# q split and split of the units' maxima on GpSimd, keys of the next batch projected from unit 0 on, GELU at other places of the plan

### What does this kernel compute?

```python
x = x + self_attention(layernorm(x))          # 2 heads, causal
Q = split_heads(layernorm(x) @ Wq + bq)       # (4, 16, 256, 8)
K = split_heads(ctx_1024 @ Wk + bk)           # (4, 16, 1601, 8)
V = split_heads(ctx_1024 @ Wv + bv)
attn = softmax(einsum('bhqd,bhkd->bhqk', Q, K) / sqrt(8), axis=-1)
x = x + einsum('bhqk,bhkd->bhqd', attn, V).merge_heads() @ Wo + bo
h = gelu(layernorm(x) @ W1.T + scale * (xn @ m1.T) + b1)   # m1, m2 from 16 tokens of the batch
x = x + h @ W2.T + scale * (h @ m2.T) + b2
```

### Which lines change?

The split of each unit's maxima goes from VectorE to GpSimd, and so does that of the queries in batches 1 to 3. In SIDE the keys of the next batch (`K0` to `K3`) are projected from step 9 of unit 0 to step 3 of unit 1 (before: steps 2 to 9 of unit 1), and their stores come earlier in the list. The GELU of the batch before (`h0`, `h1`) goes from step 11 of unit 2 to step 3 of unit 3. The last batch, which prepares no other, gets a list of its own, SIDE_LAST, with GELU in unit 1 at step 10. At the start, the value projections of batch 0 are put between the maxima of unit 0, and the keys and queries of units 1 to 3 are loaded ahead of all values. COUNT and AHEAD are set anew.

```diff
--- before.py
+++ after.py
@@ -121,31 +121,37 @@
 
 SIDE = {
     (3, 0): [("ctx", 2)],
-    (3, 1): [("prep", "ln1", 2)], (3, 4): [("prep", "xT", 2)], (3, 5): [("post", "out", -1)],
-    (3, 7): [("prep", "qk", 2)], (3, 9): [("prep", "qks", 2)],
+    (3, 1): [("prep", "ln1", 2)], (3, 3): [("post", "h0", -1), ("post", "h1", -1)], (3, 4): [("prep", "xT", 2)],
+    (3, 7): [("prep", "qk", 2)], (3, 8): [("post", "out", -1)], (3, 9): [("prep", "qks", 2)],
     (0, 1): [("prep", "e0", 1), ("prep", "e1", 1)], (0, 4): [("prep", "soft", 1)], (0, 5): [("prep", "v", 1)],
     (0, 6): [("prep", "pn", 1), ("post", "OT", -1)], (0, 8): [("post", "Wo", -1)],
-    (0, 9): [("prep", "pT0", 1), ("prep", "pT1", 1)], (0, 11): [("prep", "av", 1)], (0, 12): [("post", "ln3", -1)],
-    (1, 0): [("prep", "wo", 1)], (1, 1): [("post", "x3T", -1)], (1, 2): [("prep", "K0", 1)],
-    (1, 3): [("prep", "ln2", 1)], (1, 4): [("prep", "K1", 1)], (1, 5): [("prep", "x2T", 1)],
-    (1, 7): [("prep", "q", 1)], (1, 8): [("prep", "K2", 1)], (1, 9): [("prep", "K3", 1), ("prep", "split", 1)],
-    (1, 10): [("prep", "store0", 1)],
-    (2, 1): [("prep", "V0", 1)], (2, 2): [("prep", "store1", 1)], (2, 3): [("prep", "V1", 1)],
-    (2, 4): [("post", "low", -1)], (2, 5): [("prep", "V2", 1)], (2, 7): [("prep", "V3", 1)],
-    (2, 8): [("prep", "load", 1)], (2, 11): [("post", "h0", -1), ("post", "h1", -1)],
+    (0, 9): [("prep", "K0", 1)], (0, 10): [("prep", "pT0", 1), ("prep", "pT1", 1)], (0, 11): [("prep", "K1", 1)],
+    (0, 12): [("prep", "av", 1), ("post", "ln3", -1)],
+    (1, 0): [("prep", "K2", 1)], (1, 1): [("prep", "wo", 1), ("post", "x3T", -1)], (1, 3): [("prep", "K3", 1)],
+    (1, 4): [("prep", "ln2", 1), ("prep", "store0", 1)], (1, 6): [("prep", "x2T", 1)],
+    (1, 8): [("prep", "q", 1), ("prep", "store1", 1)], (1, 9): [("prep", "split", 1)],
+    (1, 11): [("post", "low", -1)],
+    (2, 0): [("prep", "V0", 1)], (2, 3): [("prep", "V1", 1)], (2, 6): [("prep", "V2", 1)], (2, 8): [("prep", "V3", 1)],
+    (2, 9): [("prep", "load", 1)],
+}
+
+SIDE_LAST = {
+    (0, 6): [("post", "OT", -1)], (0, 8): [("post", "Wo", -1)], (0, 11): [("post", "ln3", -1)],
+    (1, 0): [("post", "x3T", -1)], (1, 3): [("post", "low", -1)], (1, 10): [("post", "h0", -1), ("post", "h1", -1)],
+    (2, 2): [("post", "out", -1)],
 }
 PREP_FIRST = ["ln1", "xT", "qk", "qks", "K0", "K1", "e0", "e1", "K2", "K3", "store0", "soft", "pn", "v", "pT0", "pT1",
-              "av", "store1", "wo", "ln2", "x2T", "q", "split", "V0", "V1", "V2", "V3", "load"]
+              "av", "store1", "wo", "ln2", "x2T", "q", "split"]
 PREP_SECOND = ["ln1", "xT", "qk", "qks"]
 POST_LAST = ["OT", "Wo", "ln3", "x3T", "low0", "low1", "h0", "h1", "out"]
 
 
 
-AHEAD = (14, 14, 8, 9)
+AHEAD = (14, 13, 7, 10)
 AHEAD_FIRST = 6
-COUNT = ((2, 1, 3, 2, 2, 2, 2, 3, 2, 1, 2, 2, 2), (2, 3, 2, 2, 3, 3, 3, 3, 3, 2, 1, 3, 3),
-         (3, 3, 3, 3, 2, 3, 3, 3, 2, 2, 3, 3, 4), (3, 2, 3, 2, 3, 2, 3, 2, 3, 2, 2, 2, 3))
-COUNT_FIRST = (3, 2, 3, 3, 2, 3, 3, 3, 3, 2, 2, 3, 2)
+COUNT = ((2, 1, 2, 2, 2, 2, 2, 2, 2, 2, 3, 2, 2), (3, 3, 2, 3, 2, 3, 3, 3, 3, 2, 2, 3, 3),
+         (3, 3, 3, 3, 3, 3, 3, 3, 2, 2, 3, 2, 3), (3, 2, 2, 3, 3, 3, 2, 2, 3, 2, 2, 2, 2))
+COUNT_FIRST = (3, 2, 3, 3, 2, 3, 3, 3, 2, 2, 2, 2, 3)
 TURN_AT = (11, 11, 11, 10)
 
 
@@ -179,7 +185,7 @@
             plan.append(("norm", v - 1))
         if t == TURN_AT[u] and v + 1 < UNITS:
             plan.append(("mT", v + 1))
-        for *what, off in SIDE.get((u, t), []):
+        for *what, off in (SIDE if b < B - 1 else SIDE_LAST).get((u, t), []):
             if 0 <= b + off < B:
                 plan.append((*what, b + off))
         if t >= 2:
@@ -190,9 +196,16 @@
     return plan
 
 
-START_PLAN = ([("prep", name, 0) for name in PREP_FIRST] + [("ctx", 1)] +
-              [("prep", name, 1) for name in PREP_SECOND] + [("M", 0, k) for k in range(MU)] +
-              [("M", 1, k) for k in range(4)] + [("mT", 0)] + [("M", 1, k) for k in range(4, AHEAD_FIRST)])
+def start_plan():
+
+    plan = [("prep", name, 0) for name in PREP_FIRST] + [("prep", name, 1) for name in PREP_SECOND]
+    for i in range(4):
+        plan += [("M", 0, k) for k in range(8 * i, 8 * i + 8)] + [("prep", f"V{i}", 0)]
+    plan += [("prep", "load", 0), ("ctx", 1)] + [("M", 1, k) for k in range(4)] + [("mT", 0)]
+    return plan + [("M", 1, k) for k in range(4, AHEAD_FIRST)]
+
+
+START_PLAN = start_plan()
 END_PLAN = ([("PV", UNITS - 1, KT - 2), ("PV", UNITS - 1, KT - 1), ("norm", UNITS - 1)] +
             [("post", name, B - 1) for name in POST_LAST])
 PLAN = START_PLAN + [item for v in range(UNITS) for item in unit_plan(v)] + END_PLAN
@@ -427,6 +440,11 @@
                 load_queries(b, u)
                 load_values(b, u)
 
+            def load_rest(b):
+                for u in range(1, UB):
+                    load_keys(b, u)
+                    load_queries(b, u)
+
             for item in PLAN:
                 kind = item[0]
                 if kind == "norm" and item[1] % UB == 3 and item[1] < UNITS - 1:
@@ -457,12 +475,15 @@
                                          q_parts[:, Q_PART[t0], :].unsqueeze(1).to_broadcast([P, t1 - t0, S]))\
                                 .then_inc(queries_written, 16)
                         load_queries(b, 0)
+                        if b == 0:
+                            load_rest(b)
                     elif name == "load":
                         load_values(b, 0)
-                        load_unit(b, 1)
-                        if b == 0:
-                            load_unit(b, 2)
-                            load_unit(b, 3)
+                        if b:
+                            load_unit(b, 1)
+                        else:
+                            for u in range(1, UB):
+                                load_values(b, u)
                             sp.dma_start(w_sb[:, W_FIRST:W_N], weights[:, W_FIRST:W_N]).then_inc(out_weights_in, 16)
                 elif kind == "post" and item[1] == "x3T" and item[2] < B - 1:
                     b = item[2]
@@ -506,7 +527,22 @@
 
             for item in PLAN:
                 kind = item[0]
-                if kind == "prep":
+                if kind == "M" and item[2] == MU - 1:
+                    v = item[1]
+                    pool.wait_ge(unit_max_done, v + 1)
+                    if v:
+                        s, n = RING["mT", v - 1]
+                        pool.wait_ge(drained[s], n + 1)
+                    first_part(max_parts[:, :, 0], neg_max[:, v % 2, :]).then_inc(max_split, 1)
+                    pool.wait_ge(max_split, 4 * v + 1)
+                    g.tensor_tensor(max_rest[:, :], neg_max[:, v % 2, :], max_parts[:, :, 0], ALU.subtract)\
+                        .then_inc(max_split, 1)
+                    pool.wait_ge(max_split, 4 * v + 2)
+                    first_part(max_parts[:, :, 1], max_rest[:, :]).then_inc(max_split, 1)
+                    pool.wait_ge(max_split, 4 * v + 3)
+                    g.tensor_tensor(max_parts[:, :, 2], max_rest[:, :], max_parts[:, :, 1], ALU.subtract)\
+                        .then_inc(max_split, 1)
+                elif kind == "prep":
                     name, b = item[1:]
                     if name == "K1" or name == "K3" and b:
 
@@ -531,6 +567,17 @@
                         g.tensor_tensor(rstd2[:, :], var2[:, :], C("pow")[:, 0:QT], ALU.pow).then_inc(rstd2_set, 1)
                         g.tensor_tensor(x1_bo[:, b, :, :], x1[:, :, :],
                                         W("bo").unsqueeze(1).to_broadcast([P, QT, D]), ALU.add).then_inc(x1_bo_set, 1)
+                    elif name == "split" and b:
+                        s, n = RING["prep", "q", b]
+                        pool.wait_ge(drained[s], n + 1)
+                        first_part(q_parts[:, 0, :], q_full[:, :]).then_inc(q_split, 1)
+                        pool.wait_ge(q_split, 4 * b + 1)
+                        g.tensor_tensor(q_rest[:, :], q_full[:, :], q_parts[:, 0, :], ALU.subtract).then_inc(q_split, 1)
+                        pool.wait_ge(q_split, 4 * b + 2)
+                        first_part(q_parts[:, 1, :], q_rest[:, :]).then_inc(q_split, 1)
+                        pool.wait_ge(q_split, 4 * b + 3)
+                        g.tensor_tensor(q_parts[:, 2, :], q_rest[:, :], q_parts[:, 1, :], ALU.subtract)\
+                            .then_inc(q_split, 1)
                     elif name == "pn":
                         pool.wait_ge(prsum_done, b + 1)
                         for q in range(QT):
@@ -606,16 +653,6 @@
                                      part_max[:, par, :, :, :, :].rearrange("p q a h c -> p (q a h) c"),
                                      AX.X, ALU.max, negate=True).then_inc(unit_max_done, 1)
 
-                    dve.wait_ge(unit_max_done, v + 1)
-                    v_.tensor_copy(max_parts[:, :, 0], neg_max[:, par, :]).then_inc(max_split, 1)
-                    dve.wait_ge(max_split, 4 * v + 1)
```

(17 more changed lines are left out.)

### What did one profiled run look like?

How to read it: one execution, slowest core, us unless ns; L and a number is a source line. 1 busy time by engine, 2 the same in 40 slices (tenths; PEclk the granted TensorE clock), 3 DMA queues, 4 the chain that set the end, 5 groups by cost and what they waited for, 6 DMA issues and landing times.

```text
span 464.7 us, 9609 instructions
## 1 busy us (share of the span) xinstructions
PE 389.1 (84%) x3640; PEld 178.6 (38%) x3640; DVE 332.3 (72%) x782; ACT 300.4 (65%) x624; POOL 100.6 (22%) x113
## 2 busy tenths in 40 slices
PE   0636889999878998997998989979589999997956
PEld 0325224343333443442543534425234344332425
DVE  2523898689866998888588897898558999980022
ACT  1313016688655788875588588867477889889632
POOL 3631100217300012258200103277000003300010
PEclk9955755699897999997699999998979999998877
DMA  6062471000555303101643321105420321000000
GB/s 249 6 215 83 129 214 65 1 1 2 169 159 156 84 2 85 48 1 55 223 130 79 89 64 29 47 1 189 147 78 1 95 85 49 1 2 0 13 1 11
DMA packets 22315, 35.56 MB, mean 77 GB/s; under 512 B 1622, under 2 KB 19814, under 8 KB 22270
## 3 DMA queue, kind: packets, MB, share of 16 engines
q1 hardware_dynamic: 22270, 34.95, 24.3%
HBM read 19.15 MB, written 11.96 MB: 67 GB/s over the span
## 4 chain that ended last, share of the span: by engine, by line
PE 44%; DVE 32%; DMA 8%; ACT 6%; SPq 4%; issue 4%; POOL 2%; POOLq 0%; ACTq 0%; DVEq 0%
DVE part_max L601 20%; PE wsum L915 15%; PE score L929 9%; PE ring L946 6%; DMA k_unit<-k_rows 4%; DMA k_rows<-k_parts 2%; ACT probs L786 2%; PE ring L1082 2%; SPq L449 2%; PE ring L1033 1%; DMA q_rows<-q_parts 1%; DVE q_parts L683 1%; PE ring L982 1%; PE ring L971 1%; PE ring L1073 1%
## 5 line engine op out<-in xcount | busy, mean ns | idle before, releaser
L601 DVE TENSOR_REDUCE part_max<-ring 128x1 f32<-128x401 f32 x512 | 259.8, 567 | 52.2 <-PE ring L946 50.8
L786 ACT ACTIVATE probs<-score 128x512 f32<-128x512 f32 (+1 forms) x416 | 224.2, 596 | 75.3 <-PE score L929 73.0
L946 PE MATMUL ring<-k_unit,q_unit 51*128 51x401 bf16 x512 | 155.0, 370 | 16.9 <-DMA k_unit<-k_rows 10.5
L915 PE MATMUL wsum<-probs,v_unit 128*32 128x256 f32 (+1 forms) x1664 | 143.9, 418 | 1.2 <-ACT unit_ctx L791 0.8
L929 PE MATMUL score<-q_unit,k_unit 51*128 51x256 bf16 (+1 forms) x832 | 129.9, 290 | 7.9 <-ACT probs L786 7.3
L929 PEld LDWEIGHTS score<-q_unit,k_unit 51*128 51x128 bf16 (+1 forms) x832 | 47.7, 99 | 107.2 <-ACT probs L786 65.9
L946 PEld LDWEIGHTS ring<-k_unit,q_unit 51*128 51x128 bf16 x512 | 49.7, 98 | 44.9 <-DVE part_max L601 23.6
L915 PEld LDWEIGHTS wsum<-probs,v_unit 128*32 128x32 f32 (+1 forms) x1664 | 34.9, 111 | 52.7 <-issue 29.7
L797 ACT ACTIVATE q_unit<-ring 3x512 bf16<-3x512 bf16 x32 | 18.6, 583 | 29.1 <-PE ring L957 28.9
L546 POOL TENSOR_TENSOR qk_rot<-rope_a,rope_b 128x512 f32<-128x512 f32 x4 | 5.1, 1270 | 105.3 <-DVE rope_b L648 105.3
L551 POOL TENSOR_TENSOR var<-mv,c_sb 128x2 f32<-128x2 f32 x4 | 0.8, 196 | 116.8 <-DVE mv L724 116.8
(11 more groups left out here) (102 smaller groups left out, 309.1 us busy)
## 6 DMA issues: line engine op xcount, KB each, us to landing
k_unit<-k_rows SPq DMA_DIRECT2D x32, 300.2 KB
v_unit<-v_aug SPq DMA_DIRECT2D x16, 234.0 KB, 6.5
ctx_sb<-ctx_t SPq DMA_DIRECT2D x4, 800.5 KB, 9.3
k_rows<-k_parts SPq DMA_DIRECT2D x4, 601.5 KB, 3.4
k_rows<-k_parts SPq DMA_DIRECT2D x4, 599.2 KB, 5.0
k_rows<-k_parts SPq DMA_DIRECT2D x4, 401.0 KB, 4.1
k_rows<-k_parts SPq DMA_DIRECT2D x4, 399.5 KB, 5.1
q_unit<-q_rows SPq DMA_DIRECT2D x32, 48.0 KB
```

What stands on the lines that cost most here:

```text
L601: v_.tensor_reduce(part_max[:, par, q, head, hp, c:c + 1], ring[s][:, 0:CW], AX.X, ALU.max)\
L786: a_.activation(probs[0:rows, i % PB, :], score[i % EB][0:rows, :], ACT.Exp)\
L915: last = mm(wsum[32 * j:32 * j + 32, 0:S], v_unit[0:rows, u, VQ * t + VW * j:VQ * t + VW * j + 32], probs[0:rows, i % PB, S * (j // 2):S * ...
L946: mm(ring[s][:, 0:CW], q_unit[rows, u, hp, P * q:P * (q + 1)], k_unit[rows, u, L * hp + (CW - 1) * c:L * hp + (CW - 1) * c + CW], start=Tr ...
```

### How long did it take before?

| | before |
|---|---|
| time, median of 2 runs | 469.58 us (466.91 to 472.25) |
| profiled execution: its time, its span | 466.51 us, 464.7 us |
| mean granted TensorE clock, share of full speed | 0.882 |
| PE busy | 389.1 us (84%) |
| DVE busy | 332.3 us (72%) |
| ACT busy | 300.4 us (65%) |
| POOL busy | 100.6 us (22%) |
| chain that ended last, by engine | PE 44%, DVE 32%, DMA 8%, ACT 6%, SPq 4%, issue 4%, POOL 2% |

### What happened to the run time?

The kernel now needs 4.1% less time.

The changed kernel takes 447.37 us (median of 11 runs, 444.69 to 456.03) against 467.4 us (10 runs) for the kernel before: a ratio of 0.9585, 95% interval 0.9543 to 0.9626, so 4.2% or about 19 us faster. The profiled execution took 443.72 us, with a span of 441.9 us.

What follows compares the result with a forecast made beforehand. Bound in turn by TensorE, VectorE's row maxima and, twice, a transfer. Minus 10.5, 6.5 and 4, plus 3.5, gave about 17.5 us off 467.4 us: 452 us predicted, range 443 to 464.

Steps and rivals of the forecast that it cites:

- VectorE's relief: Both splits leave VectorE: 19.5 us of work in all, a third counted on the path, minus 6.5 us.
- The waits for keys: TensorE's two waits at maxima of the next batch's first unit, for keys through DRAM, vanish: minus 10.5 us, all on path.
- Early keys cost nothing: Keys projected some seven steps earlier should lie ready; the sum held no cost for their new place.
- The q split's part of that relief: Two slow VectorE operations, 6.1 and 4.8 us over four batches, leave in three batches: some 8 us of work.
- GELU out of the last units: Last batch: GELU and table loads, 4.1 us of ScalarE, move to a VectorE-limited stretch; output product leaves too: minus 4 us.
- Value projections at the start: Four projections between the maxima of unit 0 each hold a ring buffer and TensorE: plus 2.5 us together.
- The strongest other side: Maxima's split queues on GpSimd behind key split and weight sums; engines wait some 3 us in eight units: 476 us.
- plus 1 us for a longer chain on GpSimd: GpSimd's split of the maxima has a longer chain than VectorE's: about 1 us where it shows.

### Why was the prediction right, and where its terms were off?

**The main cause.** The kernel is 19 us faster because the keys of the next batch, which go through DRAM, lie ready when TensorE asks for them. Put back to their old place alone, with all else changed, the kernel took 463.1 us, 0.7% below the kernel before and within the error of it; moved early alone, in the kernel before, it took 453.7 us, 2.7% faster. The second cause is VectorE's relief by the splits on GpSimd: taken back alone it gave 459.0 us, done alone 457.6 us (2.1% faster). Neither is enough alone. Their gains alone, 2.7% and 2.1%, add up to more than the 4.2% of the whole change. The runs point to the rest of it (the new start, new counts, GELU and other work at other places): each of the two parts was slower with the rest than without it, by 1.2% (459.0 against 453.7 us, keys early) and 1.5% (463.1 against 457.6 us, splits on GpSimd). The new counts were set for the whole, so the rest may cost less when both parts are in place; that was not run. Which piece of the rest costs the time is open too; with the keys early the first unit ended 4.3 us later with the rest (102.9 against 98.6 us), but the old order of the start put back alone gained nothing.

**The sum.** The prediction's 17.5 us came close to the measured 19 us, its 452 us to 447.4 us. But that is in part luck: the balance of terms that were too small and of costs that were not named.

- *The waits for keys, 10.5 us, all on the path.* The step held. With the keys moved alone both waits were gone, the two units that had waited 4.8 and 5.7 us became 7.0 and 7.1 us shorter, and the kernel gained 12.4 us (2.7% of 467 us), net of 5.3 us that unit 0, which got the projections, took more. The prediction priced the wait and left the slow clock behind it out: around the first one TensorE was busy 1.14 of 5 us, and in the 5 us behind it the granted clock was 0.53, near the lower of its two levels, where it had been 1.00. How much of the 3.6 us beyond the waits that makes is open, since the same unit of another batch, which had no wait for keys, became 1.9 us shorter too.
- *Early keys cost nothing.* This was implied and was wrong. Key projections and GpSimd's key split now stand in the batch's first unit (unit 0) and early in its second (unit 1). Unit 0 of two batches went from 43.7 to 50.5 us, and to 42.8 us with the keys late again. Unit 1 of three batches took 22.1 or 22.2 us each at the full granted clock with the keys late, and 23.8, 28.4 and 22.1 us at 0.93, 0.77 and 1.00 in the changed kernel, so there the price is the slow clock. TensorE's waits for row maxima, all together, rise from 2.8 to 9.9 us when the keys move early in the changed kernel.
- *VectorE's relief, 19.5 us of work, a third of it on the path, 6.5 us.* Both numbers were low: the splits alone gave 9.9 us, and 11.7 us came back when they were taken back. By lines 23.7 us of work left VectorE (11.4 for the maxima, 12.3 for q), but its busy time fell by only 10.5 us, since two normalisations that the diff doesn't touch went from 0.39 us to 1.13 and 1.02 us, 10.9 us more in all. They are slow in the changed kernel and with the splits back on VectorE (1.01 us each), and quick (0.39 us) with the keys late, so the key split beside them does it, not the moved splits. What the share missed is a wait: TensorE waited 14.8 us in all for row maxima in the kernel before and 2.7 us with the splits moved alone, 9.9 us in the changed kernel and 20.0 us with the splits back on VectorE. These differences, 12.1 and 10.1 us, are close to the two gains. In each of three batches the q split's slow operations held VectorE for 3.4 us, the row maxima came late, and behind TensorE's gap the granted clock was low (0.54 in the 5 us behind that of batch 2).
- *The q split's part of that relief, 8 us.* This size belonged to the old plan. There the split ran beside the key split, its last two operations took 1.50 and 1.88 us, and the whole split 13.7 us over four batches. With the keys moved, the split on VectorE and the rest of the change in place those two took 0.29 and 0.43 us, the whole 5.7 us. With the keys moved alone the split met GpSimd's weight sums instead: its first operation took 2.23 us in two batches, the whole 9.6 us. So moving the keys cures part of the q split; how much depends on what it stands beside then.
- *GELU out of the last units, 4 us.* Cut at the ends of the units, the traces show units 2 and 3 of the last batch at 18.5 instead of 21.6 and at 12.8 instead of 16.6 us, and unit 1, which got GELU, at 21.4 instead of 17.7 us: 3.2 us net. The last unit had run at a granted clock of 0.84 behind GELU's gap, now at 1.00. With GELU put back the kernel took 454.2 us, which is more, but its interval is too wide to size it.
- *Value projections at the start, plus 2.5 us.* The first turned maxima came 4.9 us later than before, the first unit ended 2.2 us later, and putting the old order back alone gave 448.3 us: no measurable difference.
- *The strongest other side, maxima waiting in GpSimd's order behind key split and weight sums.* It didn't come: TensorE waited 1.6 us in all for the split maxima. The prediction's plus 1 us for a longer chain on GpSimd is of that size too: the first unit's split took 1.1 us there, where VectorE had taken 0.8. From the second unit on, each unit's last maximum stands two or more steps ahead of the turn, which gave GpSimd the time.

The slow operations can be seen in the kernel before, on VectorE and GpSimd around the q split of batch 2 (start, us, instruction), and below them TensorE's busy time and granted clock in that stretch and the next (busy us of TensorE, its weight loads, VectorE, ScalarE and GpSimd with counts, granted clock, DMA share, GB/s):

```profile
209.95 0.28 DVE L677 CAST q_parts<-q_full 128x256 bf16<-128x256 f32 x1
210.27 0.43 DVE L679 TENSOR_TENSOR q_rest<-q_full,q_parts 128x256 f32<-128x256 f32 x1
210.35 1.73 POOL L505 TENSOR_TENSOR k_parts<-k_full,c_sb 128x802 bf16<-128x802 f32 x1 [2.18 <-ACT k_full L828]
210.74 1.50 DVE L681 CAST q_parts<-q_rest 128x256 bf16<-128x256 f32 x1
212.16 1.71 POOL L519 TENSOR_TENSOR k_rest<-k_full,k_parts 128x802 f32<-128x802 f32 x1
212.27 1.88 DVE L683 TENSOR_TENSOR q_parts<-q_rest,q_parts 128x256 bf16<-128x256 f32 x1
...
210.00:215.00 5.00, 2.16 (x35) 1.00 (x35) 4.90 (x7) 2.42 (x5) 4.50 (x3) 1.00 0.00 0
215.00:220.00 5.00, 5.00 (x45) 1.69 (x37) 4.16 (x9) 3.34 (x6) 4.92 (x8) 0.54 0.33 97
```

VectorE's first two operations take 0.28 and 0.43 us. Once GpSimd has begun an operation of 802 columns, VectorE's next two end just after GpSimd's (212.24 after 212.08, 214.15 after 213.87): as if each waited for the other engine's operation to be over. Row maxima, which read what TensorE wrote, kept their mean of 567 ns before and after. The Trainium skill, "SBUF — State Buffer", section "Who interferes with whom", says that VectorE shares a port pair with GpSimd which one of them holds for a whole instruction while the other is blocked, that a cast or a tensor_scalar can need it and an operation with two SBUF inputs contends with GpSimd's reads, and that tensor_reduce on trn2 never contends. The trace agrees, with 1.50 against 0.29 us for the cast and no change for the row maxima.

### What carries over to other kernels?

Taking a wait away can give more than the wait, where TensorE's clock is low behind it (14.1 us in the two units that had waited 10.5); but look also at what the moved work stands beside in its new place, for there it made untouched operations nearly three times as long. Ask of work on a busy engine not only what share of its time is on the path, but which engine waits behind it and for how long: the 10.3 us that TensorE waited for row maxima at the turn, in the kernel before, come close to the 9.9 us that the splits alone gave. Price an operation by its time alone and by its time beside the other engine, and ask which of the two the new plan leaves: a slow operation may be cured by another part of the same change. Undo each part in the changed kernel and also do it alone in the old one: the two answers needn't agree (12.4 and 15.7 us for the keys, within their intervals), and the pair tells what the rest of the change costs. Before a difference in one stretch is put down to an edit, see how much that stretch differs between executions of the same plan.

### What did the runs show of the hardware?

- The clock after a gap: with TensorE busy 1.14 of 5 us the granted clock fell from 1.00 to 0.53 in the next 5 us, and with 2.16 of 5 us from 1.00 to 0.54; in the changed kernel's unit 2, with TensorE busy 97%, it stayed at 1.00 in all three batches.
- GpSimd does small splits at nearly VectorE's speed: 0.21 us for 128x8, where VectorE took 0.17 to 0.19. At 128x256 it took 0.67 us for the last operation of the q split, against 0.43 us on VectorE undisturbed.
- A small VectorE operation can be held as long as a large one. With the splits on VectorE, the cast of 8 columns took 0.18 us where GpSimd did nothing and 1.92 us where it came beside GpSimd's weight sums (two operations of 1.26 us), and ended just after the second of them (213.27 after 213.23):

```profile
211.35 1.92 DVE L631 CAST max_parts<-neg_max 128x8 bf16<-128x8 f32 x1
...
211.97 1.26 POOL L594 TENSOR_TENSOR w_all<-w_add,w_sb 128x512 f32<-128x512 f32 x1
```
